# Attention's second chunk of maxima: zero-padded queries against the projected keys, and 8 of its 42 steps placed at the end of the projections

## Chip, cores, metric

The kernel runs on all 8 NeuronCores of one Trainium2 chip, one image of a batch of 8 on each core, with no exchange between them. The metric is the device time in microseconds (us) of the slowest core.

## What is computed

The reference is a chain of three layers on an activation of 8 x 56 x 56 x 64: a group norm with a relu-squared similarity "convolution", then a conformer block, then a mixture of experts. The change touches only the self-attention inside the conformer block:

```python
def _mhsa(x, ...):                      # x: (B, T=3136, D=64), 4 heads of 16
    h = _ln(x, a_ng, a_nb)
    q, k, v = split(h @ qkv_w.T + qkv_b)
    scores = einsum('bhqd,bhkd->bhqk', q, k) * hd ** (-0.5)
    attn = softmax(scores + bias[None], axis=-1)   # bias: relative position
    o = einsum('bhqk,bhkd->bhqd', attn, v)
    return o @ out_w.T + out_b
```

## The kernel before

Each core works through the program in blocks; a barrier over all engines stands between two blocks. Two of them matter here.

**The projections' block** computes a feed-forward layer and norms, and then, for seven pieces (`kc`, 448 columns each) of the 3136 positions, the projected queries and keys. TensorE writes a piece's queries (even `u`) and keys (odd `u`) to PSUM (`project`); ScalarE copies each twice, as float16 into `Q4` (the buffer Z2) or `K4` (the buffer G), counted by `qk_hi`, and as float32 into one of four slots of `F4`, counted by `qk_copied`; GpSimd subtracts the one from the other to get the low parts `LO4` (L949), counted by `low_ready`. ScalarE waits before it writes slot `u % 4` until the subtraction of `u - 4` is done. In the layout of `Q4` and `K4` head h has the 32 rows from 32 h. When all is projected, DMAs on SyncE's and GpSimd's queues rearrange the high and low parts into `QB` and `KB` (96 rows per head, two more rows for the maxima): `scatter`, L938. These are the buffers that the scores read.

The softmax needs an upper bound of each query's row beforehand, which is subtracted within the score matmul. Queries are taken in seven chunks `m` of 192, 384 and then five times 512 (`AWIDTHS`). For each chunk a row of **max steps** runs: `pe_max_step` makes two 128 x 448 score tiles on TensorE into one of two pairs of PSUM banks, and `dve_max_step` takes their maximum over the columns on VectorE (L743) and then frees the pair (`max_read`). Chunk 0 has 21 steps, chunk 1 has 42, chunk 2 has 56. Chunk 0's steps stand in the projections' block, on zero-padded queries `QM` (one head's 32 rows filled, the other 96 zero) against `K4`. After the last step four small VectorE instructions (`dve_max_of_chunk`, L751 to L757) and `pe_max_rows` turn the maxima into rows of `QB`.

**The attention block** begins on TensorE with a wait for all of those DMAs (`high_landed`, `low_landed`). ScalarE begins with a table load (L1086), VectorE with `dve_lone_heads` (L1062 to L1068, which make the queries `QP` for chunks 2 and on). Then chunk i runs over 25 key tiles j. Per tile TensorE issues four groups of scores (L1020, one per head, four 32-key matmuls each), one group of value products (L990) from three tiles back, and the max steps of chunk i + 1; ScalarE takes the exponentials (L1058). The order within a tile is the string `01aV2bc3`: scores of heads 0 and 1, slot a, values, scores 2, slots b and c, scores 3. `steps_at` spreads the steps of chunk i + 1 evenly over the 63 slots a, b, c of the first 21 tiles, and gives the last four tiles the first steps of chunk i + 2 (`ahead`). Chunk 1's steps, all 42 of which run in chunk 0 of the attention, read 96 rows of `QB` and `KB`.

Of the kernel before, what the change touches and what calls it, by code (L numbers as in the profile page):

```python
# [11 lines left out]
F16 = mybir.dt.float16  # L12
# [14 lines left out]
HEADS, HD = 4, 16  # L27
QC = 448
NQC = T // QC
AWIDTHS = [192, 384, 512, 512, 512, 512, 512]  # L30
NAC = len(AWIDTHS)
AT0 = [sum(AWIDTHS[:i]) for i in range(NAC + 1)]
# [12 lines left out]
SCORE_ROWS = 32  # L45
MROW = 3 * SCORE_ROWS
# [30 lines left out]
def build(nc, x, tables, trig, iota, sel, params, dw, w_conv, w_f1u, w_f1d, w_f2u, w_f2d,  # L77
          wqk, wv, wo, w_pw1, w_pw2, w_gate, b_gate, w_e1, w_e2, w_e3, out):
    with ExitStack() as ctx:
        def sb(name, shape, dt=F32):  # L80
            return ctx.enter_context(nc.sbuf_tensor(name, shape, dt))
# [35 lines left out]
        QB = sb("QB", [128, HEADS, T], F16)  # L117
# [35 lines left out]
        Q4, K4 = HI4  # L153
        F4 = prf[:, 0:4 * QC].rearrange("p (a n) -> p a n", a=4)
        LO4 = [XHL[:, part, :] for part in range(2)]
        QM = prf[:, 2 * FB * CH:2 * FB * CH + HEADS * AWIDTHS[0] // 2].bitcast(F16).rearrange("p (h n) -> p h n", h=HEADS)
        XM = sb("XM", [ATILE, QT * HEADS, 32], F16)
        pmx = sb("pmx", [ATILE, QT * HEADS, NQC])
        mx = sb("mx", [ATILE, QT * HEADS])
# [13 lines left out]
        def isem(name):  # L173
            return sem(name)
# [13 lines left out]
        up_ready, silu_ready, down_ready, u_ready = isem("up_ready"), isem("silu_ready"), isem("down_ready"), isem("u_ready")  # L188
        feat_ready, qk_ready, qk_hi, qk_copied, low_ready, v_ready, v_copied, v_zeroed = [
            isem(n) for n in ("feat_ready", "qk_ready", "qk_hi", "qk_copied", "low_ready", "v_ready", "v_copied", "v_zeroed")]  # L190
        qm_zeroed, qm_ready, lone_set, qp_ready = isem("qm_zeroed"), isem("qm_ready"), isem("lone_set"), isem("qp_ready")
        high_landed, low_landed = isem("high_landed"), isem("low_landed")
        st_ready, exp_ready, o_part, o_copied = [isem(n) for n in ("st_ready", "exp_ready", "o_part", "o_copied")]
# [501 lines left out]
        def steps_of(m):  # L695
            return NQC * steps_per_kc(m)
# [10 lines left out]
        def max_column(m, t, h):  # L707
            return HEADS * t + (h if m < 2 else 2 * (h % 2) + h // 2)

        def pe_max_step(pe, m, p):  # L710
            g = steps_before(m) + p
            kc, n = divmod(p, steps_per_kc(m))
            keys, bank = slice(QC * kc, QC * (kc + 1)), 3 + 2 * (g % 2)

            if m == 2 and p == 0:
                pe.wait_ge(qp_ready, 2)
            pe.wait_ge(max_read[g % 2], g // 2 + 1)

            def operands(h, queries):
                if m == 1:  # L720
                    return QB[0:MROW, h, queries], KB[0:MROW, h, keys]
                if m:
                    rows = slice(2 * SCORE_ROWS * (h // 2), 2 * SCORE_ROWS * (h // 2 + 1))
                    return QP[rows, h % 2, queries], K4[rows, keys]
                return QM[:, h, queries], K4[:, keys]

            if n < HEADS // 2 * full_tiles(m):
                t, pair = divmod(n, 2)
                for e in range(2):
                    q, k = operands(heads_of(m, pair)[e], slice(AT0[m] + ATILE * t, AT0[m] + ATILE * (t + 1)))  # L730
                    mm = pe.matmul(ps[:, bank + e, 0:QC], q, k, start=True, stop=True)  # L731
            else:
                for h in range(HEADS):
                    half = slice(HTILE * (h % 2), HTILE * (h % 2 + 1))
                    q, k = operands(h, slice(AT0[m + 1] - HTILE, AT0[m + 1]))
                    mm = pe.matmul(ps[half, bank + h // 2, 0:QC], q, k, start=True, stop=True)
            mm.then_inc(max_ready, 1)
# [8 lines left out]
        def dve_max_of_chunk(dve, m):  # L746
            n, steps = max_columns(m), steps_before(m + 1)
            for slot in range(2):

                dve.wait_ge(max_read[slot], 1 + (steps + 1 - slot) // 2)  # L750
            dve.tensor_reduce(mx[:, 0:n], pmx[:, 0:n, :], AX.X, ALU.max).then_inc(mstep, 1)  # L751
            dve.wait_ge(mstep, m * 4 + 1)
            dve.tensor_scalar(mx[:, 0:n], mx[:, 0:n], -1.0 / MSCALE, None, ALU.mult).then_inc(mstep, 1)
            dve.wait_ge(mstep, m * 4 + 2)
            dve.tensor_copy(XM[:, 0:n, 0], mx[:, 0:n]).then_inc(mstep, 1)
            dve.wait_ge(mstep, m * 4 + 3)
            dve.tensor_tensor(XM[:, 0:n, 1], mx[:, 0:n], XM[:, 0:n, 0], ALU.subtract).then_inc(mstep, 1)  # L757

        def pe_max_rows(pe, m, bank):

            pe.wait_ge(mstep, m * 4 + 4)
            for h in range(HEADS):
                out_rows = slice(32 * h, 32 * h + 32)
                for t in range(full_tiles(m)):
                    mm = pe.matmul(ps[out_rows, bank, ATILE * t:ATILE * (t + 1)], XM[:, max_column(m, t, h), :], ident16[:, :],
                                   start=True, stop=True)
                if half_tile(m):
                    half = slice(HTILE * (h % 2), HTILE * (h % 2 + 1))
                    mm = pe.matmul(ps[out_rows, bank, AWIDTHS[m] - HTILE:AWIDTHS[m]], XM[half, HEADS * full_tiles(m) + h // 2, :],
                                   ident16[half, half], start=True, stop=True)  # L770
            mm.then_inc(mrow_ready, 1)
# [7 lines left out]
        with nc.Block() as block:  # L779
# [8 lines left out]
            @block.tensor  # L788
            def _(pe):
                def project(i):  # L790

                    pe.wait_ge(norm_ready, NCH * LN_A + min((QC * (i + 1) - 1) // CH + 1, NCH))
                    for part in range(2):
                        u = 2 * i + part
                        if u >= 2:

                            pe.wait_ge(qk_copied, u - 1)
                        pe.matmul(ps[:, QKBANK[part], 0:QC], wqk_sb[:, part, :], hS[:, QC * i:QC * (i + 1)],
                                  start=True, stop=True).then_inc(qk_ready, 1)

                def project_values(g):

                    if g >= 2:
                        pe.wait_ge(v_copied, g - 1)
                    for j in range(4 * g, min(4 * g + 4, KT)):
                        mm = pe.matmul(ps[:, VBANK[g % 2], 128 * (j % 4):128 * (j % 4) + 128], hS[:, key0(j):key0(j) + 128], wv_sb[:, :], start=True, stop=True)
                    mm.then_inc(v_ready, 1)

                pe_norm_pair(pe, LN_T, X, Z, CS["ffn1"], ready2=norm_ready)
                pe_ffn(pe, 0, LN_F1, f1u, f1d)  # L810

                pe_norm_pair(pe, LN_MHSA, U, Z, CS["mhsa"], u_ready, 0, norm_ready, NCH * LN_MHSA)


                project(0)
                project(1)

                pe.wait_ge(norm_ready, NCH * (LN_A + 1))
                pe.wait_ge(qm_ready, HEADS)
                for kc in range(NQC):  # L820

                    pe.wait_ge(qk_hi, 2 * (kc + 1))
                    for n in range(PER_KC):
                        pe_max_step(pe, 0, PER_KC * kc + n)
                        if n < 2 and 2 * kc + n + 2 < NQC:
                            project(2 * kc + n + 2)
                        for g, step in enumerate(VALUES_AFTER):
                            if step == PER_KC * kc + n:
                                project_values(g)

                pe.wait_ge(qk_copied, 2 * NQC)
                pe_max_rows(pe, 0, QKBANK[0])

            @block.scalar
            def _(act):
# [47 lines left out]
            def _(dve):  # L883
# [47 lines left out]
                for p in range(steps_of(0)):  # L931
                    dve_max_step(dve, 0, p)
                dve_max_of_chunk(dve, 0)

            def scatter(queue, dst, k, src, landed):

# [4 lines left out]
            @block.gpsimd  # L941
            def _(pool):
                pool.memset(QM[:, :, :], 0.0).then_inc(qm_zeroed, 1)
                pool.memset(V[0:KDUP, KT - 1, :], 0.0).then_inc(v_zeroed, 1)
                for u in range(2 * NQC):
                    cols = slice(QC * (u // 2), QC * (u // 2 + 1))
                    pool.wait_ge(qk_hi, u + 1)
                    pool.wait_ge(qk_copied, u + 1)
                    pool.tensor_tensor(LO4[u % 2][:, cols], F4[:, u % 4, :], HI4[u % 2][:, cols], ALU.subtract).then_inc(low_ready, 1)  # L949

                pool.wait_ge(low_ready, 2 * NQC)
                for dst, k, src in ((KB, 1, LO4[1]), (QB, 2, LO4[0])):
                    scatter(pool, dst, k, src, low_landed)
# [9 lines left out]
        with nc.Block() as block:  # L963
# [11 lines left out]
            def turn(i):  # L975

                return KT - TURN_TILES

            def ahead(m):

                return steps_of(m - 1) * (KT - turn(m - 2)) // KT if 2 <= m < NAC else 0

            def pe_values(pe, i, k):
# [730 lines left out]
```

## Time and profile before

| | |
|---|---|
| median of 3 runs | 979.61 us (979.19 to 980.27) |
| the profiled execution, own time | 982.83 us |
| its span (slowest core, core 5) | 980.9 us, so 1.9 us lie around it |
| spans of the 8 cores | 971.3 to 980.9 us |
| TensorE / VectorE / ScalarE / GpSimd busy | 91% / 72% / 66% / 14% |
| chunk 0's first score to chunk 1's last max step (core 5) | 266.37 to 313.34 us |

A page of the profile lists busy times by engine and by line; the trace behind it gives each instruction's start and duration. PE is TensorE, DVE is VectorE, ACT is ScalarE, POOL is GpSimd, SP is SyncE. In a row of the timeline the words in brackets are the idle time of the engine just before it and what ended it. Neighbouring instructions of one kind are merged into one row (x4). PEclk is TensorE's granted clock as a share of 2.4 GHz: 0.50 is 1.2 GHz.

### The profile page before, as it was taken

The numbers are of one execution on the slowest core, as the hardware profiler recorded it, in microseconds if no ns is written. First come the engines' busy times: TensorE is split into PE (matmuls) and PEld (weight loads), VectorE is DVE, ScalarE is ACT, GpSimd is POOL, SyncE is SP. The second block draws the span as 40 slices with busy tenths as digits, with TensorE's granted clock in tenths as the row PEclk, the third lists the DMA queues.
The fourth block names the chain that finished last, engine by engine and source line by source line (L and its number), as shares of the span: only waits on it lengthen the run. The fifth ranks groups of instructions, "written<-read, shape, count | busy, mean of one in ns | idle before, by whom it ended". The sixth has DMA issues, their size and how long they took to land. (4 is left out here: it accounts for less than half of the span.)

```text
span 980.9 us, 19570 instructions; the slowest of 8 cores (971.3 to 980.9 us)
## 1 busy us (share of the span) xinstructions
PE 892.9 (91%) x7992; PEld 328.9 (34%) x7992; DVE 702.8 (72%) x997; ACT 649.7 (66%) x1267; POOL 136.8 (14%) x128
## 2 busy tenths in 40 slices
PE   4989999898598998998999999999898998899998
PEld 3433333333333332222222222223244433333333
DVE  2676777647699898998988989840069647877775
ACT  3545655775345768888888887899963476566654
POOL 0597000006000000000000000000100001334433
PEclk9998999998789999999999999999998998999999
DMA  8000000001700000000000000000000000000000
GB/s 205 2 1 1 1 1 1 0 1 26 172 1 2 1 3 1 1 2 1 2 2 1 1 2 1 2 2 2 2 0 1 1 1 1 1 11 6 6 6 10
DMA packets 10393, 11.91 MB, mean 12 GB/s; under 512 B 7904, under 2 KB 8736, under 8 KB 10144
## 3 DMA queue, kind: packets, MB, share of 16 engines
q1 hardware_dynamic: 9632, 8.41, 3.8%
q0 software_dynamic: 384, 1.61, 0.7%
q8 instruction: 63, 1.03, 0.4%
q10 hardware_dynamic: 288, 0.66, 0.3%
q14 instruction: 26, 0.21, 0.1%
HBM read 5.05 MB, written 0.80 MB: 6 GB/s over the span
## 5 line engine op out<-in xcount | busy, mean ns | idle before, releaser
L1058 ACT ACTIVATE PR<-ps 128x512 f32<-128x512 f32 (+2 forms) x700 | 333.5, 637 | 96.8 <-PE ps L1020 93.5
L743 DVE TENSOR_REDUCE pmx<-ps 128x2 f32<-128x896 f32 x343 | 356.2, 1086 | 50.1 <-PE ps L731 47.1
L1020 PE MATMUL ps<-QB,KB 98*32 98x512 f16 (+2 forms) x2800 | 202.4, 360 | 20.6 <-DMA KB<-G 8.6
L990 PE MATMUL ps<-PR,V 128*32 128x512 f32 (+2 forms) x1400 | 165.6, 547 | 1.1 <-ACT PR L1058 1.1
L452 DVE TENSOR_TENSOR PR<-PR 128x784 f32<-128x784 f32 x100 | 100.2, 1042 | 40.9 <-ACT PR L534 40.8
L534 ACT ACTIVATE PR<-ps 128x784 f32<-128x784 f32 x100 | 77.6, 823 | 61.5 <-PE ps L407 61.1
L1020 PEld LDWEIGHTS ps<-QB,KB 98*32 98x32 f16 x2800 | 62.1, 95 | 164.5 <-ACT PR L1058 101.7
L731 PE MATMUL ps<-G,hall 64*128 64x448 f16 x560 | 92.4, 360 | 11.4 <-DVE pmx L743 11.3
L1265 ACT ACTIVATE PR<-ps 128x448 f32<-128x448 f32 x112 | 61.1, 547 | 51.2 <-PE ps L1215 50.3
L1296 DVE TENSOR_TENSOR PR<-PR,ps 128x448 f32<-128x448 f32 x112 | 69.3, 621 | 33.1 <-ACT PR L1265 33.1
L426 PE MATMUL ps<-PR,V 128*64 128x392 f32 x400 | 79.2, 515 | 4.7 <-DVE PR L452 4.6
L1215 PE MATMUL ps<-XHL,e_hi 64*128 64x448 f16 x448 | 72.8, 358 | 0.4 <-DVE V L1438 0.4
L1575 POOL TENSOR_SCALAR X<-X,par 128x392 f32<-128x392 f32 x4 | 5.1, 1287 | 460.6 <-POOLq L963 460.6
L1309 POOL TENSOR_TENSOR PR<-PR 128x448 f32<-128x448 f32 x48 | 54.6, 1137 | 100.1 <-DVE PR L1285 100.1
L731 PEld LDWEIGHTS ps<-G,hall 64*128 64x128 f16 x560 | 24.8, 93 | 114.5 <-DVE pmx L743 57.1
L407 PE MATMUL ps<-XHL 64*128 64x392 f16 x600 | 60.8, 332 | 0.9 <-PEq L245 0.9
L1135 PE MATMUL ps<-PR,e 128*64 128x448 f32 x224 | 55.3, 572 | 4.1 <-DVE PR L1285 4.1
L1215 PE MATMUL ps<-XHL,e_lo 64*128 64x448 f16 x224 | 50.3, 355 | 0.0
L1072 DVE COPY XHL<-ps 128x512 f32<-128x512 f32 (+2 forms) x7 | 4.4, 622 | 58.7 <-PE ps L990 58.7
L990 PEld LDWEIGHTS ps<-PR,V 128*32 128x32 f32 x1400 | 35.3, 110 | 28.6 <-ACT PR L1058 12.8
L407 PEld LDWEIGHTS ps<-XHL 64*128 64x128 f16 x600 | 25.3, 95 | 44.8 <-ACT PR L534 26.0
L574 PE MATMUL ps<-QB,tab 128*128 128x392 f32 x80 | 35.1, 521 | 4.6 <-DVE QB L610 2.7
(223 smaller groups left out, 894.7 us busy)
## 6 DMA issues: line engine op xcount, KB each, us to landing
QB<-Z SPq DMA_DIRECT2D x8, 196.0 KB, 6.6
KB<-G SPq DMA_DIRECT2D x8, 196.0 KB, 8.2
KB<-in_w_e SPq DMA_DIRECT2D x2, 512.0 KB, 8.7
xt<-in_x SPq DMA_DIRECT2D x2, 392.0 KB, 6.8
KB<-XHL POOLq DMA_DIRECT2D x4, 196.0 KB, 6.7
QB<-XHL POOLq DMA_DIRECT2D x4, 196.0 KB, 9.5
out<-V SPq DMA_DIRECT2D x7, 112.0 KB, 2.0
tab<-in_tables ACTq DMA_DIRECT2D x1, 576.0 KB, 4.2
```

What stands on the lines that cost most here:

```text
L407: mm = pe.matmul(ps[:, 2 * s + h, 0:CH], XHL[rows, key_part, key0(j):key0(j) + 128], XHL[rows, part, ds(i * CH + HALF * h, CH)], start=(t ...
L426: mm = pe.matmul(ps[64 * h:64 * h + 64, 6 + i % 2, 0:CH], T0[:, k, :], SM[:, n % NSM, CH * h:CH * (h + 1)], start=(k == 0), stop=(k == KT ...
L452: dve.tensor_tensor(SM[:, n % NSM, :], r, r, ALU.mult).then_inc(simsq_ready, 1)
L534: act.activation(RL[:, n % RELU_SLOTS, :].rearrange("p (h n) -> p h n", h=2), ps[:, 2 * s:2 * s + 2, 0:CH], ACT.Relu).then_inc(relu_ready, 1)
L731: mm = pe.matmul(ps[:, bank + e, 0:QC], q, k, start=True, stop=True)
L743: dve.tensor_reduce(pmx[:, 2 * n:2 * n + 2, kc:kc + 1], ps[:, 3 + 2 * (g % 2):5 + 2 * (g % 2), 0:QC], AX.X, ALU.max).then_inc(max_read[g % ...
L990: mm = pe.matmul(ps[32 * h:32 * h + 32, 7, 0:w], V[:, k, 32 * h:32 * h + 32], PR[:, k % PV_SLOTS, h, 0:w], start=(k == 0), stop=(k == KT - 1))
L1020: mm = pe.matmul(ps[KEY_TILE * q:KEY_TILE * (q + 1), score_bank(i, n), 0:AWIDTHS[i]], KB[0:MROW + 2, h, keys], QB[0:MROW + 2, h, chunk(i)] ...
L1058: act.activation(PR[:, j % PV_SLOTS, h, 0:AWIDTHS[i]], ps[:, score_bank(i, n), 0:AWIDTHS[i]], ACT.Exp).then_inc(exp_ready, 1)
L1215: mm = pe.matmul(ps[:, 2 * s + k, 0:QC], w[rows, e, :], XHL[rows, part, ds(i * QC, QC)], start=(n == 0), stop=(n == len(terms) - 1))
L1265: act.activation(SL[:, e % NH, :], ps[:, 2 * hidden_slot(i, e), 0:QC], ACT.Silu).then_inc(gsilu_ready, 1)
L1296: dve.tensor_tensor(HB[:, e % NH, :], SL[:, e % NH, :], ps[:, 2 * hidden_slot(i, e) + 1, 0:QC], ALU.mult).then_inc(hid_ready, 1)
```

## The change

Chunk 1's max steps read new operands: `QM1`, zero-padded queries of chunk 1 (columns 192 to 576 of `Q4`), kept in a part of `PR` that chunk 0 leaves free, and `K4` as it is projected. So they no longer need the DMAs. GpSimd fills `QM1`: a memset at the block's start, and four copies of 32 x 384 behind the subtraction of u = 5. With `FIRST_AHEAD = 8` eight of the 42 steps move into the projections' block: two ahead of `pe_max_rows` of chunk 0 and six behind it on TensorE, all eight behind `dve_max_of_chunk` of chunk 0 on VectorE. `ahead(1)` is 8 then, so that `steps_at` spreads 34 instead of 42 steps over the 63 slots.

```diff
+        QM1 = PR[:, 4, :, AWIDTHS[0]:AWIDTHS[0] + AWIDTHS[1] // 2].bitcast(F16)
...
+        FIRST_AHEAD = 8
...
+            if m == 1 and p == 0:
+                pe.wait_ge(qm1_ready, HEADS)
...
                 if m == 1:
-                    return QB[0:MROW, h, queries], KB[0:MROW, h, keys]
+                    return QM1[:, h, queries.start - AT0[1]:queries.stop - AT0[1]], K4[:, keys]
...
+                for p in range(2):
+                    pe_max_step(pe, 1, p)
                 pe.wait_ge(qk_copied, 2 * NQC)
                 pe_max_rows(pe, 0, QKBANK[0])
+                for p in range(2, FIRST_AHEAD):
+                    pe_max_step(pe, 1, p)
...
                 dve_max_of_chunk(dve, 0)
+                for p in range(FIRST_AHEAD):
+                    dve_max_step(dve, 1, p)
...
+                pool.memset(QM1, 0.0).then_inc(qm1_zeroed, 1)
...
+                    if u == 5:
+                        pool.wait_ge(qm1_zeroed, 1)
+                        pool.wait_ge(low_ready, u + 1)
+                        for h in range(HEADS):
+                            rows = slice(SCORE_ROWS * h, SCORE_ROWS * (h + 1))
+                            pool.tensor_copy(QM1[rows, h, :], Q4[rows, AT0[1]:AT0[2]]).then_inc(qm1_ready, 1)
+                            pool.wait_ge(qm1_ready, h + 1)
...
             def ahead(m):
+                if m == 1:
+                    return FIRST_AHEAD
```

TensorE, first tiles of attention chunk 0, before (L1020 are scores, L731 a max step's matmuls, two to a step, L990 the values):

```order
L1020 MATMUL ps<-QB,KB 32x192 x12
L731 MATMUL ps<-KB,QB 128x448 x4
L1020 MATMUL ps<-QB,KB 32x192 x16
L731 MATMUL ps<-KB,QB 128x448 x4
L1020 MATMUL ps<-QB,KB 32x192 x16
L731 MATMUL ps<-KB,QB 128x448 x4
L1020 MATMUL ps<-QB,KB 32x192 x12
L990 MATMUL ps<-PR,V 32x192 x4
```

The same place in the changed kernel, from the end of the projections on (line numbers there: L737 max steps, L771 and L775 the max rows, L1042 scores):

```order
L771 MATMUL ps<-ident,XM 32x128
L775 MATMUL ps<-ident,XM 32x64
L737 MATMUL ps<-G,PR 128x448 x12
L785 UNCONDITIONAL_BRANCH
L1096 UNCONDITIONAL_BRANCH
L1042 MATMUL ps<-QB,KB 32x192 x12
L737 MATMUL ps<-G,PR 128x448 x2
L1042 MATMUL ps<-QB,KB 32x192 x12
L737 MATMUL ps<-G,PR 128x448 x2
L1042 MATMUL ps<-QB,KB 32x192 x4
```

Six steps stand ahead of the block's closing branch now, and the first tile has one step in place of two. On VectorE, at the same boundary, before:

```order
L743 TENSOR_REDUCE pmx<-ps 128x2 x21
L757 TENSOR_TENSOR XM<-mx,XM 128x6
L779 UNCONDITIONAL_BRANCH
L1068 TENSOR_SCALAR hall<-Z,lone 128x3136 x2
L743 TENSOR_REDUCE pmx<-ps 128x2 x42
```

and in the changed kernel:

```order
L749 TENSOR_REDUCE pmx<-ps 128x2 x21
L763 TENSOR_TENSOR XM<-mx,XM 128x6
L749 TENSOR_REDUCE pmx<-ps 128x2 x8
L785 UNCONDITIONAL_BRANCH
L1090 TENSOR_SCALAR hall<-Z,lone 128x3136 x2
L749 TENSOR_REDUCE pmx<-ps 128x2 x34
```

Eight reductions have moved ahead of the barrier and of `dve_lone_heads`. On GpSimd, among the subtractions of the changed kernel (Z is the buffer of the queries' high parts, G that of the keys'; the copies' PR is `QM1`):

```order
L962 TENSOR_TENSOR XHL<-PR,G 128x448
L968 COPY PR<-Z 32x384 x4
L962 TENSOR_TENSOR XHL<-PR,Z 128x448
```

The four copies stand between the sixth and the seventh subtraction; before, those two were neighbours.

## Rows read from the trace of the kernel before

**Rows 1.** The profile's page: span, and busy time by engine.

```profile
span 980.9 us, 19570 instructions; the slowest of 8 cores (971.3 to 980.9 us)
PE 892.9 (91%) x7992; PEld 328.9 (34%) x7992; DVE 702.8 (72%) x997; ACT 649.7 (66%) x1267; POOL 136.8 (14%) x128
```

**Rows 2.** Stretches: length, busy PE, PEld, DVE, ACT, POOL; PEclk, DMA share, GB/s.

```profile
255.60:266.40 10.80, 1.25 (x12) 0.76 (x12) 3.01 (x12) 3.03 (x7) 0.00 (x0) 0.68 0.84 177
266.40:276.30 9.90, 9.66 (x83) 3.55 (x84) 6.27 (x6) 4.10 (x15) 0.00 (x0) 0.50 0.01 2
276.30:310.00 33.70, 31.64 (x462) 11.65 (x464) 33.46 (x33) 16.60 (x64) 0.00 (x0) 1.00 0.01 2
```

**Rows 3.** Timeline of the slowest core around the attention block's start.

```profile
259.88 1.28 ACT L1086 ACT_TABLE_LOAD   x1 [0.72 <-PEq L779]
260.53 1.98 DVE L1068 TENSOR_SCALAR hall<-Z,lone 128x3136 f16<-128x3136 f16 x2
266.37 0.67 PE L1020 MATMUL ps<-QB,KB 98*32 98x192 f16 x12 [8.60 <-DMA KB<-G]
266.83 0.78 ACT L1058 ACTIVATE PR<-ps 128x192 f32<-128x192 f32 x3 [5.67 <-PE ps L1020]
```

**Rows 4.** Timeline of DVE, projections and first tiles of chunk 0.

```profile
222.88 3.94 DVE L930 COPY PR<-Z 32x192 f16<-32x192 f16 x4
255.57 0.20 DVE L751 TENSOR_REDUCE mx<-pmx 128x6 f32<-128x42 f32 x1
256.22 0.18 DVE L757 TENSOR_TENSOR XM<-mx,XM 128x6 f16<-128x6 f32 x1
...
267.94 2.09 DVE L743 TENSOR_REDUCE pmx<-ps 128x2 f32<-128x896 f32 x2 [5.43 <-PE ps L731]
276.30 24.68 DVE L743 TENSOR_REDUCE pmx<-ps 128x2 f32<-128x896 f32 x24 [0.92 <-PE ps L731]
```

**Rows 5.** Timeline of PE: a projections' step; chunk 0's tiles 1, 2, 4, 16, 17, 21.

```profile
242.25 0.54 PE L731 MATMUL ps<-G,PR 128*128 128x448 f16 x2 [0.78 <-DVE pmx L743]
...
268.58 1.14 PE L1020 MATMUL ps<-QB,KB 98*32 98x192 f16 x16
269.65 1.68 PE L731 MATMUL ps<-KB,QB 96*128 96x448 f16 x4
271.26 1.14 PE L1020 MATMUL ps<-QB,KB 98*32 98x192 f16 x16
...
276.75 0.43 PE L1020 MATMUL ps<-QB,KB 98*32 98x192 f16 x12
...
301.52 0.43 PE L1020 MATMUL ps<-QB,KB 98*32 98x192 f16 x12
302.43 0.55 PE L731 MATMUL ps<-KB,QB 96*128 96x448 f16 x2
303.16 0.55 PE L731 MATMUL ps<-KB,QB 96*128 96x448 f16 x2 [0.18 <-DVE pmx L743]
303.64 0.43 PE L1020 MATMUL ps<-QB,KB 98*32 98x192 f16 x12
...
311.88 0.43 PE L1020 MATMUL ps<-QB,KB 98*32 98x192 f16 x12
```

**Rows 6.** Timelines of POOL and ACT in the projections; POOL's casts by form.

```profile
231.97 1.03 POOL L949 TENSOR_TENSOR XHL<-PR,G 128x448 f16<-128x448 f32 x1 [0.46 <-ACT PR L877]
237.77 0.54 ACT L877 ACTIVATE PR<-ps 128x448 f32<-128x448 f32 x1
L492 POOL CAST ident<-tab 128x128 f16<-128x128 f32 x1 | 0.3, 291 | 0.1
L493 POOL CAST sel<-KB 128x1024 f16<-128x1024 f32 x1 | 1.7, 1665 | 0.1
```

**Rows 7.** Timeline of core 2 (span 973.6 us) at the same boundary.

```profile
250.44 0.20 DVE L751 TENSOR_REDUCE mx<-pmx 128x6 f32<-128x42 f32 x1
260.00 0.67 PE L1020 MATMUL ps<-QB,KB 98*32 98x192 f16 x12 [7.36 <-DMA KB<-G]
```

More of the change, by code:

```diff
@@ L190, in build @@
             isem(n) for n in ("feat_ready", "qk_ready", "qk_hi", "qk_copied", "low_ready", "v_ready", "v_copied", "v_zeroed")]
+        qm1_zeroed, qm1_ready = isem("qm1_zeroed"), isem("qm1_ready")
         qm_zeroed, qm_ready, lone_set, qp_ready = isem("qm_zeroed"), isem("qm_ready"), isem("lone_set"), isem("qp_ready")
```

## The prediction

> **What bounds the kernel now.** I read the page first: TensorE is busy 91% of 980.9 us, VectorE 72% [rows 1]. That average says nothing about the place of the change, so I took the busy times by stretch, then the timeline of the two blocks. Three stretches of core 5, the slowest, matter [rows 2].
>
> From 255.6 to 266.4 nobody computes much: TensorE is busy 1.25 of 10.8 us, VectorE 3.01, and DMA has 0.84 of its time. The timeline tells what ends this gap: the first scores start at 266.37 after 8.60 us of waiting, released by the last of the rearranging DMAs [rows 3]. Those DMAs wait only for projected queries and keys, not for any max step.
>
> From 266.4 to 276.3 TensorE's clock is granted at 0.50 (1.2 GHz) and TensorE is busy 9.66 of 9.90 us, VectorE only 6.27: TensorE bounds these tiles. A tile with its two max steps takes 2.68 us (268.58 to 271.26) [rows 5]. After 276.3 the clock is granted at 1.00 [rows 2].
>
> From 276.3 to 310 the clock is full. VectorE is busy 33.46 of 33.70 us and its reductions stand end to end, 24 in 24.68 us, 1.03 us each [rows 2, 4]. TensorE looks busy too (31.64), but its second step of a tile starts 0.73 us after the first (302.43, 303.16), while the work behind that second step starts 0.48 us after it (303.64), and the row names VectorE as the releaser [rows 5]. So about 0.25 us of each tile is waiting for VectorE. The tiles from 276.75 to 311.88 are 17 in 35.13 us, 2.07 each: two reductions [rows 5].
>
> **What the change costs and saves.** *The gap.* VectorE ends the chain of chunk 0's maxima at 256.22 + 0.18 = 256.40 [rows 4]. Eight reductions at 1.03 us end at 264.64. TensorE feeds them: its `pe_max_rows` waits for the same 256.40 as before, with two steps already done ahead, and a step takes it 0.48 us at full clock or 1.68 / 2 = 0.84 at half [rows 5], both under 1.03. ScalarE was let through the barrier 0.72 us after its last instruction [rows 3]; I take 0.72 for VectorE too, so the attention block opens at 265.36 in place of 259.88. Then:
>
> - TensorE still waits for the DMAs until 266.37: no loss, 1.0 us of cover left.
> - ScalarE's table load (1.28) ends at 266.64; its first exponential was at 266.83 [rows 3]: no loss, 0.2 us of cover left.
> - `dve_lone_heads` (short memsets, then two products of 1.98 us together) ended at 262.51, 2.63 us after the opening. It ends at 267.99 now; the first reduction was at 267.94 [rows 3, 4]: no loss, and no cover left.
>
> Other cores have less. Core 2 goes from its chain to its first score in 9.56 us, core 5 in 10.80 [rows 3, 4, 7]; there ScalarE would be ready at 250.44 + 0.83 + 8.24 + 0.72 + 1.28 = 261.51, against a first exponential 0.46 us after 260.00: 1.05 us late. The slowest core decides, so I charge 0.3 us.
>
> *Chunk 0 of the attention.* 34 steps on 63 slots give 8 tiles with one step and 13 with two. VectorE needs 34 x 1.03 = 35.0 us for 21 tiles, 1.67 each. TensorE without the wait needs 2.12 - 0.25 = 1.87 us for a two-step tile (301.52 to 303.64) and 1.87 - 0.48 = 1.39 for a one-step tile: (13 x 1.87 + 8 x 1.39) / 21 = 1.69. The two nearly tie. The steps are spread so that two PSUM pairs can even them out; I take 1.72. If they evened out nothing, each one-step tile would take 1.39 and each two-step tile 2.07: 1.81.
>
> The half-clock part I keep until 276.3, since TensorE is again idle for over 3 us (about 263 to 266.4). A one-step tile there is 2.68 - 0.84 = 1.84. Tiles 0 to 3 have 1, 2, 1 and 2 steps. Before, tile 0 took 2.21 (266.37 to 268.58) and tile 4 began at 276.75; with 0.84 less in tiles 0 and 2 it begins at 275.1, and at 276.3 about 0.4 of tile 4 is done. Left are 16.6 tiles x 1.72 = 28.6 us. Tile 21 begins at 276.3 + 28.6 = 304.9, against 311.88: 7.0 us earlier. With 1.67 it is 7.9, with 1.81 5.5.
>
> *The operands.* A step on zero-padded queries against `K4` took 0.54 us in the projections, one on `QB` and `KB` 0.55 [rows 5]: nothing.
>
> *Tiles 21 to 24 and all later chunks* keep their steps: nothing.
>
> *GpSimd.* The memset of `QM1` runs at the block's start, some 45 us before GpSimd's first subtraction: nothing. The four copies (32 x 384, float16) are the one price that the trace does not show. Nearest from below: a cast of 128 elements per row 0.291 us. One of 1024 took 1.665, so a straight line gives 0.68 at 384, and 2.7 us for four. From above: VectorE's own copies of 32 x 192 for `QM`, 3.94 us for four, made while GpSimd subtracted [rows 4]; at twice the length that is 7.9 us. I take 2.7. They begin at 233.0, when u = 5 is subtracted. ScalarE's copy of u = 10 (237.77) waits for the subtraction of u = 6, 1.03 us long [rows 6]. So 237.77 - 1.03 - 233.0 = 3.7 us of copies are hidden by GpSimd's lead. Beyond that each microsecond delays the projections, and with them the DMAs and the whole kernel. At 2.7: nothing. At 7.9: 4.2 us.
>
> On these copies the Trainium skill ("GPSIMD Engine Reference", section 8, Key points) says that GpSimd shares its SBUF interfaces with VectorE and contends with VectorE's two-port modes or two-input instructions. VectorE's copies beside GpSimd's subtractions (0.98 us for 192 elements per row) would agree. In the stretch of the new copies VectorE only reduces from PSUM, so by that rule the copies would run at their own speed and the sum keeps 7.0; by the 0.98 row it would be 2.8.
>
> Sum: -7.0 + 0.3 = **-6.7 us**. The profiled execution took 982.83 us (span 980.9 and 1.9 around it), so a like one would take 976.1. The median of the three runs is 979.61, 3.2 us lower; the saving is the same: **972.9 us**.
>
> **Rivals.** *TensorE is the bound of chunk 0* (chance 0.14). For: it is busy 94% of the stretch. Against: the 0.25 us per tile. If only its own time for eight steps were saved, that is 8 x 0.48 = 3.8 us: 975.8. A page's rule bears on which engine to believe: the Trainium skill ("Perfetto Trace Analysis", section Identifying the Most-Contended Engine) calls matmul busy time a poor measure and prefers weight-load busy time, here 11.65 of 33.70 us; the trace agrees so far as TensorE's 94% holds waits.
>
> *The copies hold up the projections* (0.07): 7.9 us of copies leave 2.5 us of the saving, 977.1.
>
> *The clock stays full over the gap* (0.06), since TensorE now works until 263. For: it fell only within the idle gap before (0.68 on its mean). Against: TensorE would be busy less than half of that time and still idle 3 us. Then 21 x 1.69 to 1.72 us replace 45.5: 9.4 to 10.0 less, 969.9 with the late start.
>
> *Slower: the clock comes back later* (0.06). TensorE has fewer matmuls per tile while it is at half speed. A tile there averages (13 x 2.68 + 8 x 1.84) / 21 = 2.36 us against 1.72, so each further microsecond at 0.50 costs 1 - 1.72 / 2.36 = 0.27 us. The saving is gone when it lasts 25 us longer; with half clock through the rest of chunk 0, 16.6 x 0.64 = 10.6 us are lost: 983.5. Against: TensorE stays almost fully busy at half speed with either number of steps. As a rule of its own, the Trainium skill ("TensorE: Matmul & The Clock Gate", Part 1) has the slow clock as the default, which activity releases.
>
> *No change* (0.05): the start of chunk 1 waits for something else and gives the time back. I see no such wait; the maxima of chunk 1 would come earlier too.
>
> **Numbers.** My forecast, a start still set by the DMAs and a chunk 0 at 1.67 to 1.81 us per tile, has 0.62; its own range is 5.0 to 8.0 us less, 971.6 to 974.6. The range out to the copies at their dear end and the full clock at the other is 969.8 to 977.2. What a measurement here can tell from no change is 0.2%, 2 us. Faster: 0.62 + 0.14 + 0.07 + 0.06 = 0.89; same 0.05; slower 0.06.
>
> **What would show it.** VectorE: eight reductions end to end after the chain, ending some 9.1 us after its start. TensorE's first scores still released by a DMA, 10.8 us after that start on a core like core 5, with the granted clock at 0.50. The four copies in under 3.7 us and ScalarE's copy of u = 10 not waiting for GpSimd. In chunk 0, at full clock, tiles of some 1.72 us, and VectorE no longer end to end. From chunk 1's first tile on the same as before. I am wrong if the first scores are released by the barrier, if the copies take over 3.7 us, or if a tile at full clock takes over 1.85 us.

## The result, and the profile after

The changed kernel takes 970.5 us (median of 4 runs, 969.96 to 973.64) against 979.4 us for the kernel before on the same chip (979.01 to 980.27). The ratio is 0.9915, with a 95% interval of 0.9892 to 0.9937: 8.3 us less by the ratio, 6.2 to 10.6 by its interval. The forecast was 6.7 us less, 972.9 us.

The page of the profiled execution, its slowest core again core 5, to be set beside [rows 1]:

```profile
span 971.8 us, 19577 instructions; the slowest of 8 cores (963.6 to 971.8 us)
PE 890.6 (92%) x7992; PEld 327.3 (34%) x7992; DVE 703.2 (72%) x997; ACT 650.1 (67%) x1267; POOL 140.8 (14%) x133
```

TensorE's busy time is 2.3 us less (890.6 against 892.9), so most of the 9.1 us by which this core's span is shorter was its idle time. The same three stretches as in [rows 2] (length, busy time of PE, PEld, DVE, ACT and POOL, PEclk, DMA share, GB/s): from the chain of chunk 0's maxima to the first scores, on to the rise of the clock, and then at full clock:

```profile
253.30:264.10 10.80, 5.66 (x23) 1.54 (x22) 10.07 (x19) 3.05 (x7) 0.00 (x0) 0.78 0.88 183
264.10:273.00 8.90, 8.75 (x80) 2.60 (x80) 6.50 (x7) 4.09 (x15) 0.00 (x0) 0.50 0.01 2
273.00:297.00 24.00, 24.00 (x384) 9.35 (x382) 23.03 (x23) 15.02 (x56) 0.00 (x0) 1.00 0.01 2
```

The first has the same 10.8 us as before, but VectorE is busy for 10.07 of them in place of 3.01. The timeline of this boundary, to be set beside [rows 3, 4]:

```profile
253.29 0.20 DVE L757 TENSOR_REDUCE mx<-pmx 128x6 f32<-128x42 f32 x1
254.03 8.19 DVE L749 TENSOR_REDUCE pmx<-ps 128x2 f32<-128x896 f32 x8
262.50 1.28 ACT L1108 ACT_TABLE_LOAD   x1 [5.62 <-PEq L785]
263.15 1.98 DVE L1090 TENSOR_SCALAR hall<-Z,lone 128x3136 f16<-128x3136 f16 x2
264.13 0.67 PE L1042 MATMUL ps<-QB,KB 98*32 98x192 f16 x12 [3.04 <-DMA KB<-G]
264.60 0.78 ACT L1080 ACTIVATE PR<-ps 128x192 f32<-128x192 f32 x3 [0.81 <-PE ps L1042]
```

The eight reductions stand end to end and end at 262.22, the block opens at 262.50, and TensorE still waits for the last DMA until 264.13. The chain to the first scores takes 10.84 us; it was 10.80.

TensorE and VectorE in chunk 0 at full clock, to be set beside [rows 5]:

```profile
273.22 0.43 PE L1042 MATMUL ps<-QB,KB 98*32 98x192 f16 x12
...
279.74 0.43 PE L1042 MATMUL ps<-QB,KB 98*32 98x192 f16 x12
279.85 8.24 DVE L749 TENSOR_REDUCE pmx<-ps 128x2 f32<-128x896 f32 x8 [0.17 <-PE ps L737]
...
295.17 0.43 PE L1042 MATMUL ps<-QB,KB 98*32 98x192 f16 x12
```

From 273.22 to 295.17 there are 13 tiles, 1.69 us each; they were 2.07.

GpSimd's copies and ScalarE's copy of u = 10, to be set beside [rows 6]:

```profile
231.47 2.18 POOL L968 COPY PR<-Z 32x384 f16<-32x384 f16 x4
233.74 1.03 POOL L962 TENSOR_TENSOR XHL<-PR,Z 128x448 f16<-128x448 f32 x1
235.49 0.54 ACT L887 ACTIVATE PR<-ps 128x448 f32<-128x448 f32 x1
```

The four take 2.18 us, and the next subtraction ends 0.7 us ahead of the copy that needs it.

One core tells too little here, since TensorE's clock falls and rises at other moments in each core. For all kernels I therefore read four times from the timelines of all eight cores: the start of the chain of chunk 0's maxima (the first reduction into `mx`), the first score, the start of the chain of chunk 1's maxima, and the first copy of an output chunk (L1072 before). The means over the cores of the profiled execution, in us, and the ratio to the kernel before on the same chip with its 95% interval. The kernels of the rows below "changed" are described with the experiments. The fourth column holds the rest of the program behind the first copy, and in brackets how much of it the clock was at 0.50:

| kernel | chain 0 to first score | first score to chain 1 | chain 1 to first copy | first copy to end (of it at 0.50) | mean span | ratio |
|---|---|---|---|---|---|---|
| before | 10.36 | 47.28 | 13.90 | 650.5 (8.7) | 975.1 | |
| changed | 10.48 | 38.73 | 14.36 | 649.6 (4.6) | 966.4 | 0.9915 (0.9892 to 0.9937) |
| changed, again | 10.20 | 39.36 | 14.27 | 649.4 (4.1) | 965.9 | 0.9935 (0.9911 to 0.9959) |
| operands only | 10.40 | 45.67 | 14.53 | 651.3 (9.8) | 974.8 | 0.9994 (0.9979 to 1.0009) |
| 64 rows | 10.23 | 52.64 | 13.65 | 651.5 (9.6) | 981.2 | 1.0125 (1.0087 to 1.0164) |
| 4 moved | 10.13 | 41.57 | 14.07 | 651.2 (11.3) | 970.1 | 0.9937 (0.9920 to 0.9954) |
| 12 moved | 13.64 | 36.88 | 13.53 | 651.2 (10.8) | 969.1 | 0.9947 (0.9928 to 0.9966) |
| copies three times | 9.57 | 40.42 | 14.24 | 651.1 (9.8) | 972.7 | 0.9999 (0.9985 to 1.0013) |
| filled, all | 10.78 | 36.64 | 14.14 | 650.2 (7.3) | 962.6 | 0.9873 (0.9853 to 0.9894) |
| filled, gap | 10.75 | 36.63 | 13.76 | 651.6 (12.3) | 965.7 | 0.9916 (0.9900 to 0.9933) |
| filled, short | 10.56 | 36.84 | 13.95 | 651.1 (8.6) | 963.6 | 0.9893 (0.9870 to 0.9916) |
| before, filled | 10.69 | 45.41 | 14.31 | 651.2 (9.2) | 973.4 | 0.9981 (0.9963 to 0.9999) |

Nearly the whole gain of the change lies in one column: 47.28 to 38.73 is 8.55 us, the mean span fell by 8.7. The forecast had 7.0 for it. A chain that starts 0.2 us later and the columns beside it cost 0.8 us, and behind the first copy 0.9 come back, where the changed kernel spent 4.6 us at half clock in place of 8.7. That last gain is luck as far as the table shows: the kernels with 4 and with 12 moved steps spent 11.3 and 10.8 us there. Over all cores of the table's kernels, 96 in all, the time behind the first copy follows 648.1 us plus 0.31 us for each microsecond at 0.50 (correlation 0.98).

In microseconds from the first score, the clock came back to 1.00 (read from stretches of one microsecond) after 9.7 to 14.3 in the eight cores before, 11.0 on the mean, and after 3.7 to 10.0 in the changed kernel, 5.9 on the mean; in the second profile of the changed kernel it was 3.6 to 11.6, 7.5 on the mean. Core 1 of the changed kernel is one of the early ones (columns as in [rows 2]):

```profile
264.90:268.80 3.90, 3.90 (x34) 1.10 (x34) 2.89 (x3) 1.88 (x7) 0.00 (x0) 0.51 0.00 0
268.80:297.00 28.20, 27.93 (x454) 11.07 (x454) 27.36 (x28) 17.75 (x67) 0.00 (x0) 1.00 0.01 2
```

So the question for the experiments was what brings the clock back sooner: the wider operands, whose cost I had set to nothing (theory A), or the work that TensorE now has in the gap (theory B).

### The profile page after: what moved, and what is told of

It reads as the page before. It is cut to its first block and busy times, and to the rows that moved or that the text cites. A ratio compares the mean times of both kernels' runs of the same rounds, so it can differ in the third digit from the quotient of the medians.

```text
span 971.8 us, 19577 instructions; the slowest of 8 cores (963.6 to 971.8 us)
## 1 busy us (share of the span) xinstructions
PE 890.6 (92%) x7992; PEld 327.3 (34%) x7992; DVE 703.2 (72%) x997; ACT 650.1 (67%) x1267; POOL 140.8 (14%) x133
## 3 DMA queue, kind: packets, MB, share of 16 engines
q8 instruction: 63, 1.03, 0.4%
## 5 line engine op out<-in xcount | busy, mean ns | idle before, releaser
L1042 PE MATMUL ps<-QB,KB 98*32 98x512 f16 (+2 forms) x2800 | 203.6, 362 | 14.8 <-ACT QB L782 7.2
L1042 PEld LDWEIGHTS ps<-QB,KB 98*32 98x32 f16 x2800 | 62.4, 95 | 158.2 <-ACT PR L1080 107.9
L737 PE MATMUL ps<-G,hall 64*128 64x448 f16 x560 | 93.1, 363 | 11.2 <-DVE pmx L749 10.9
L1287 ACT ACTIVATE PR<-ps 128x448 f32<-128x448 f32 x112 | 61.0, 546 | 50.4 <-PE ps L1237 49.4
L737 PEld LDWEIGHTS ps<-G,hall 64*128 64x128 f16 x560 | 24.9, 93 | 115.4 <-DVE pmx L749 56.4
```

Source lines behind the costliest of these rows:

```text
L1042: mm = pe.matmul(ps[KEY_TILE * q:KEY_TILE * (q + 1), score_bank(i, n), 0:AWIDTHS[i]], KB[0:MROW + 2, h, keys], QB[0:MROW + 2, h, chunk(i)] ...
```

## The experiments

**The operands without any moved step.**

```diff
-        FIRST_AHEAD = 8
+        FIRST_AHEAD = 0
...
-                for p in range(2):
-                    pe_max_step(pe, 1, p)
```

> The new operands and their copies without any moved step (FIRST_AHEAD = 0): 42 steps on 63 slots again, on 128 rows in place of 96. In the changed kernel the clock came back 3.7 to 9.9 us after the first scores, before the change 9.6 to 14.3 us. Theory A (the wider operands let the clock come back sooner): it comes back after about 4 us here too, each earlier microsecond at full clock is worth 0.23 us (tiles of 2.07 in place of 2.68), so first score to the end of chunk 1's maxima takes about 45.5 us in place of 47.2 and the kernel about 1.5 us less than before. Theory B (the steps that TensorE does in the gap bring it back sooner): nothing changes, 47.2 us, clock back after 10 us, time as before.

The ratio is 0.9994 (0.9979 to 1.0009): no change in time. The stretch that the operands touch did change: 45.67 us in place of 47.28, and the clock came back 3.7 to 9.5 us after the first score, 5.2 on the mean. Core 5 by stretches (columns as above), to the clock's rise and behind it:

```profile
263.00:266.80 3.80, 3.68 (x34) 1.39 (x35) 2.09 (x2) 1.88 (x7) 0.00 (x0) 0.51 0.00 0
266.80:297.00 30.20, 27.93 (x408) 10.27 (x405) 29.71 (x30) 14.73 (x58) 0.00 (x0) 1.00 0.01 2
```

VectorE's timeline on the same core, from the clock's rise on:

```profile
267.07 15.44 DVE L749 TENSOR_REDUCE pmx<-ps 128x2 f32<-128x896 f32 x15 [0.44 <-PE ps L737]
```

TensorE did nothing more in the gap than before (1.24 us there), so theory B doesn't explain the early return; theory A foretold it, and its 45.5 us. VectorE is end to end again once the clock is up, as before. What A had wrong is that the 1.6 us reach the end: 0.6 are given back right behind (14.53 against 13.90), where the clock fell in six of eight cores instead of four, and 0.8 behind the first copy (651.3 against 650.5), with 1.1 us more at half clock.

**Only 64 rows of the array per step.**

```diff
-                    return QM1[:, h, queries.start - AT0[1]:queries.stop - AT0[1]], K4[:, keys]
+                    rows = slice(2 * SCORE_ROWS * (h // 2), 2 * SCORE_ROWS * (h // 2 + 1))
+                    return QM1[rows, h, queries.start - AT0[1]:queries.stop - AT0[1]], K4[rows, keys]
```

> The changed kernel, but each of chunk 1's steps reads only the 64 rows of the array that hold its two heads (the other 64 are zero anyway, so the same numbers come out); 8 steps moved as before. The two matmuls of a step share their rows, so they should still take 0.55 us together at full clock. Theory A (rows of the operands): the clock comes back late again, 10 us or more after the first scores, and first score to end of maxima takes about 40.0 us in place of 38.0 to 40.3; kernel about 1.5 us slower than the changed one, some 972. Theory B (work in the gap): the same as the changed kernel, 970.5, clock back after about 4 us in most cores.

Slower than the kernel before: 1.0125 (1.0087 to 1.0164). In six cores the clock came back 34 to 36 us after the first score, in two after 59. Core 0 in four stretches from its first score:

```profile
263.00:273.00 10.00, 9.76 (x92) 2.98 (x92) 7.86 (x12) 5.23 (x17) 0.00 (x0) 0.50 0.01 2
273.00:283.00 10.00, 10.00 (x103) 3.40 (x96) 6.17 (x6) 4.17 (x16) 0.00 (x0) 0.50 0.00 0
283.00:298.80 15.80, 15.80 (x160) 5.38 (x162) 9.53 (x9) 6.18 (x24) 0.00 (x0) 0.50 0.01 2
298.80:310.00 11.20, 11.10 (x178) 4.16 (x170) 11.09 (x12) 7.13 (x27) 0.00 (x0) 1.00 0.01 2
```

A max step of that kernel in core 0's timeline, and the value products ahead of it:

```profile
281.76 0.86 PE L1013 MATMUL ps<-PR,V 128*32 128x192 f32 x8
282.71 0.92 PE L738 MATMUL ps<-G,PR 64*128 64x448 f16 x2
283.68 1.09 DVE L750 TENSOR_REDUCE pmx<-ps 128x2 f32<-128x896 f32 x1 [1.17 <-PE ps L738]
```

TensorE has no idle time from 273 to 298.8, and the clock stays at 0.50 all the same. A step takes it 0.92 us, the same as a step of the changed kernel at half clock (0.93), and VectorE waits for it. The edit takes rows out of the array and nothing else, so here the rows are shown as the cause. Theory A had the sign right and the size far too small (40.0 us expected, 52.64 measured). Theory B is wrong: TensorE has the same work in the gap as in the changed kernel, and the clock comes back far later. With 64, 96 and 128 rows in the max steps the clock was back at the earliest after 34, 9.7 and 3.6 us. Chunk 2's max steps are on 64 rows in every kernel, and run at 1.00 (from 320 to 370 us on core 5 of the changed kernel); there the two matmuls of a step start 4 ns apart on different halves of the rows and take 0.36 us together, where those of this experiment stand on the same 64 rows, one behind the other.

**Four moved steps, and twelve.** The edit is `FIRST_AHEAD = 4`, and 12.

> The changed kernel with 4 steps moved in place of 8: 38 on 63 slots. At full clock a tile needs VectorE 38 x 1.03 / 21 = 1.86 us and TensorE 21 x 1.87 - 4 x 0.48 over 21 = 1.78, so about 1.88. If the moved steps give the gain each with VectorE's 1.03 us, half of the forecast's 7.0 us is kept: first score to end of maxima about 43.5 us with a late clock, 42 with an early one, kernel at about 975. TensorE works about 4 us less in the gap than with 8: by theory B the clock then comes back later than in the changed kernel, by theory A just as soon.

Four: 0.9937 (0.9920 to 0.9954), 6.2 us less by the ratio, where the expected 975 stood for 4.4. First score to chain 1 is 41.57, near the 42 expected with an early clock: from 45.67 with none, four steps bring 4.1 us and the next four 2.8 (38.73; 2.2 by the second profile's 39.36). The first four pay VectorE's 1.03 each; the less that the next four bring fits the two bounds of a tile, which nearly tie at eight. The clock came back after 3.7 to 9.7 us in all eight cores, about as in the changed kernel.

> The changed kernel with 12 steps moved. VectorE ends 4.1 us later in the projections' block, beyond the cover: with 8 the block opened 1.6 us ahead of the first scores and ScalarE's table load ended 0.8 us ahead of its first exponential. So the first scores come about 2.5 us later (13.0 us after the chain of chunk 0's maxima in place of 10.5), released by the barrier and not by the DMA, and the first exponential 3.3 us later. In chunk 0 TensorE bounds at 21 x 1.87 - 12 x 0.48 = 33.5 us, 1.9 less than with 8, more than VectorE's 30.9. Net about 1 us slower than the changed kernel, 971.5. If VectorE still were the bound of chunk 0, 4.1 us would come off it and 12 would be 1.6 us faster than 8.

Twelve, the timeline of core 1:

```profile
254.55 12.30 DVE L749 TENSOR_REDUCE pmx<-ps 128x2 f32<-128x896 f32 x12
...
267.13 1.28 ACT L1108 ACT_TABLE_LOAD   x1 [9.73 <-PEq L785]
267.42 0.67 PE L1042 MATMUL ps<-QB,KB 98*32 98x192 f16 x12 [1.71 <-PEq L785]
268.42 1.98 ACT L1080 ACTIVATE PR<-ps 128x192 f32<-128x192 f32 x7
```

The first scores are now released by the opening of the block and not by a DMA, 13.64 us after the chain on the mean, 3.2 later than with 8. Chunk 0 gives back 1.85 of it (36.88), the 1.9 that TensorE's bound foretold, and not the 4.1 of a kernel that VectorE bounds. The clock was a second difference: it came back after 7.2 to 8.0 us, 7.8 on the mean, against 5.9 in the changed kernel, so the 1.85 is not TensorE's bound alone. The mean span is 2.7 us longer than the changed kernel's, more than the 1 us expected, partly because chunk 1 took 1.1 us more there (its copies 64.33 us apart on the mean, against 63.23). The ratio is 0.9947 (0.9928 to 0.9966). By time alone four, eight and twelve steps are not told apart, since these intervals overlap with both of the changed kernel's; the stretches tell them apart.

**GpSimd's copies three times over.**

```diff
-                        for h in range(HEADS):
+                        for k in range(3 * HEADS):
+                            h = k % HEADS
```

> The changed kernel with GpSimd's four copies into QM1 done three times over. They took 2.18 us, so 6.5 us now, 2.8 more than the 3.7 us that the prediction found hidden. If that lead is right, ScalarE's copy of u = 10 waits for GpSimd, the chain of chunk 0's maxima and the first scores come 2.8 us later, and the kernel takes some 973.3 us. If GpSimd's lead is longer, or the wait falls elsewhere, nothing changes: 970.5.

Core 1's timeline, GpSimd's copies and the work behind them:

```profile
230.15 6.67 POOL L969 COPY PR<-Z 32x384 f16<-32x384 f16 x12
237.96 0.54 ACT L887 ACTIVATE PR<-ps 128x448 f32<-128x448 f32 x1 [2.78 <-POOL XHL L962]
238.65 2.39 PE L804 MATMUL ps<-hall,wqk_sb 96*128 96x448 f32 x4 [2.26 <-ACT PR L887]
```

One microsecond behind that, by stretches:

```profile
240.00:241.00 1.00, 1.00 (x3) 0.29 (x2) 0.00 (x0) 0.65 (x2) 1.00 (x2) 0.50 0.00 0
```

The wait is where the prediction put it, and 2.78 us long (2.44 to 3.70 over the cores): 6.67 us of copies less the 3.7 that are hidden would be 3.0. But it costs more than itself. TensorE idles 2.26 us, its clock falls to 0.50 in seven of eight cores, and the projection behind the wait runs slower: the chain of chunk 0's maxima starts at 257.4 on the mean in place of 253.3 and 252.6 in the two profiles of the changed kernel, 4.1 and 4.8 us later. Core 6, where the clock did not fall there, has the earliest chain of the eight, at 256.2. The ratio 0.9999 (0.9985 to 1.0013) says that the whole gain is gone; 973.3 us was expected.

This run also limits what the rows explain. It has the operands and the moved steps of the changed kernel, and yet the clock came back only 9.0 to 10.7 us after the first score, 10.1 on the mean. On core 1, whose first score is at 267.06:

```profile
274.00:275.00 1.00, 1.00 (x6) 0.20 (x8) 0.63 (x2) 0.42 (x2) 0.00 (x0) 0.50 0.00 0
278.00:279.00 1.00, 1.00 (x26) 0.39 (x22) 1.00 (x2) 0.33 (x1) 0.00 (x0) 1.00 0.00 0
```

First score to chain 1 is 40.42 accordingly. So 128 rows allow an early return and do not secure it.

**The changed kernel again, and with its idle times filled.** The filling matmuls read constant weights and write PSUM banks that nobody reads; all results stay as they are.

```diff
+        def pe_fill(pe, bank, count):
+            for _ in range(count):
+                pe.matmul(ps[:, bank, 0:QC], ident16[:, :], e_hi[:, :, :].rearrange("p e n -> p (e n)")[:, 0:QC], start=True, stop=True)
...
                 pe.wait_ge(norm_ready, NCH * (LN_A + 1))
+                pe_fill(pe, 2, 12)
                 pe.wait_ge(qm_ready, HEADS)
...
                 for p in range(2, FIRST_AHEAD):
                     pe_max_step(pe, 1, p)
+                    pe_fill(pe, 1, 2)
...
+                pe_fill(pe, 0, 8)
                 pe.wait_ge(high_landed, 16 * 4 * HEADS)
```

> The changed kernel once more, on the same chip as the three others of this set, to tell the 6.7 us of the forecast from the 8.9 that were measured. From the parts: the moved steps 6.9 us (45.7 us with wide operands alone against 38.7 for the first score to the end of the maxima), the wide operands 1.6 us (47.3 against 45.7), less 0.6 for a clock that falls more often behind chunk 0: 7.9 us less than before, ratio 0.992.

The changed kernel measures 0.9935 (0.9911 to 0.9959) this time. The parts that I added up gave 0.992; both intervals hold that, and both hold the forecast's 0.9932.

> The changed kernel with idle times of TensorE filled by matmuls on all 128 rows into PSUM banks that nobody reads: 12 while it waits for the copies of QM (2.5 us idle near 225), two behind each of the six moved steps, 8 ahead of the wait for the DMAs. If the low clock is what costs the time there, the clock stays at 1.00 from 220 to the end of chunk 0; the queries' and keys' projection saves about 1.5 us and chunk 0 0.28 us for each of its 4 to 10 us at half clock, 1 to 2.5 us: about 967.5. If the matmuls get in the way of the steps (a step and its two take TensorE 0.37 + 0.37 us at full clock, but 1.5 at half, above VectorE's 1.03), the eight reductions are no longer end to end and the first scores come later: 972 or more.

Core 1 by stretches, the gap and the first tiles of chunk 0:

```profile
251.00:262.00 11.00, 9.01 (x49) 3.45 (x46) 10.26 (x21) 3.29 (x7) 0.00 (x0) 1.00 0.86 183
262.00:280.00 18.00, 17.73 (x284) 7.05 (x284) 17.64 (x19) 11.69 (x44) 0.00 (x0) 1.00 0.01 2
```

Its timeline at the same place (L716 is the fill):

```profile
251.97 8.07 DVE L753 TENSOR_REDUCE pmx<-ps 128x2 f32<-128x896 f32 x8
260.36 1.67 PE L716 MATMUL ps<-e_hi,ident 128*128 128x448 f16 x8 [1.33 <-PEq L789]
261.96 0.48 PE L1048 MATMUL ps<-QB,KB 98*32 98x192 f16 x12
```

The clock stays at 1.00 from 216 us to the chain of chunk 1's maxima in all eight cores, and the eight reductions are still end to end, so the fill doesn't stand in their way. First score to chain 1 is 36.64 us, within 0.1 us in all cores, 2.1 to 2.7 less than in the changed kernel. The chain of chunk 0 starts at 250.8 on the mean, 1.8 to 2.5 us earlier. The ratio is 0.9873 (0.9853 to 0.9894), 967.7 us: faster than both kernels, 0.6% below the changed one on the same chip.

> As the run that fills all idle times, without the 12 matmuls near 225. The clock falls near 225 as before and stays at 1.00 over the gap and chunk 0: some 1 to 2.5 us less than the changed kernel, 969. The difference of the two is what the low clock costs in the projections, about 1.5 us.

0.9916 (0.9900 to 0.9933), with the same 36.63 us and a chain 0 at 253.0. So filling the gap alone gives the 2 us in chunk 0, and the half clock near 225 is worth another 2.2 us by the start of the chain (1.5 expected). By the ratios the two kernels are 4.2 us apart; 1.4 of it lies behind the first copy, with 12.3 us at half clock against 7.3. Against the changed kernel's 0.9935 filling the gap alone is 1.9 us, and the intervals overlap, so as a time this is not shown. The first scores came 10.72 us after the chain in almost every core: eight filling matmuls outlast the DMA in some.

> As the run that fills all idle times, with 4 in place of 8 filling matmuls ahead of the wait for the DMAs. With 8 the first scores came 10.72 us after the chain of chunk 0's maxima in every core, so the fill set that time and no longer the DMAs, which let them start 9.6 to 11.0 us after it in the changed kernel. With 4 the DMAs should set it again, some 0.4 us less on the mean; clock still at 1.00 through the gap and chunk 0. Ratio to before 0.987, the same as with 8 within what can be told. If four are too few and the clock falls, chunk 0 takes 38 us again in place of 36.6.

With four ahead of the wait it is 10.19 to 10.94, 10.56 on the mean, so the DMAs set it again, and the clock stays up. The ratio, 0.9893 (0.9870 to 0.9916), does not tell it from eight: the 0.2 us are too little for that.

**The kernel before, filled.** 12, 8 and 26 filling matmuls, no other edit.

> The kernel before, not changed but for filling matmuls: 12 near 225, 8 behind the max rows of chunk 0, 26 ahead of the wait for the DMAs. No step is moved and the old operands stay. If the low clock costs the kernel before what it cost the changed one, the clock stays at 1.00 and first score to end of maxima takes 21 tiles at VectorE's 2.07 us and some 1.5 behind them, 45.0 us in place of 47.3; with 1.5 to 2.2 us in the projections the kernel is 3.5 to 4.5 us faster than before, ratio 0.996. That would leave some 8 us to the moved steps alone against the run with fillings and steps (0.9873).

0.9981 (0.9963 to 0.9999), half of what I expected. The fill did what it should in the projections (chain 0 at 251.8 on the mean, 1.3 us earlier). But the clock fell once for 3.4 us in every core around the end of the projections, and in five of eight it fell again 4 to 6 us after the first score, on the 96-row operands, with two steps per tile. First score to chain 1 is 44.3 to 44.4 us in the three cores where the clock held and 45.4 to 46.5 in the others. Against the fully filled changed kernel (36.64) the moved steps with the wide operands are worth 8.8 us of that stretch. Where both have the clock at 1.00 throughout, in those three cores, it is 7.7 us: this is what the eight steps and the operands are worth without the clock's part.

## Why the prediction came out as it did

The forecast of 6.7 us less met 8.3 by the ratio (6.2 to 10.6), and 6.4 in the second measurement of the changed kernel (4.0 to 8.7).

*The first scores are still set by the DMAs.* Right: 10.48 us from the chain to the first score on the mean, 10.36 before. The barrier was cheaper than the 0.72 us that I took: the block opened 0.28 us after VectorE's end (262.22, 262.50). So ScalarE had 0.8 us of cover, not 0.2. Twelve steps show the limit from the other side.

*Eight steps off VectorE, 7.0 us in chunk 0.* Right in place and size. Between the operands alone (45.67) and the changed kernel (38.73) lie 6.94 us, 6.3 with its second profile (39.36). Tiles at full clock took 1.69 us; I had taken 1.72, for bounds of 1.67 (VectorE) and 1.69 (TensorE).

*GpSimd's copies are hidden.* Right: 2.18 us against 2.7 taken. The lead of 3.7 us is one core's: the threefold copies give 3.9 on core 1 (6.67 - 2.78) and 3.0 to 4.2 over the cores. Of the rule on SBUF interfaces shared by GpSimd and VectorE in the Trainium skill ("GPSIMD Engine Reference", section 8, Key points), the trace bears out the side used there: beside reductions from PSUM the copies ran at 0.55 us for 384 elements, under the 0.68 of the straight line, and 3.6 times as fast per element as VectorE's own beside GpSimd's subtractions (0.98 us for 192). No run tried the copies beside a two-input instruction of VectorE.

*"The operands ... nothing".* This is the term that was mis-sized. A step takes the same time on 96 and on 128 rows (0.55 us at full clock); that part holds. But the rows change when the clock rises: the wide operands alone take 1.6 us off chunk 0 (1.0 us net of what comes right behind, and none of it at the end). With it the half-clock stretch, which I kept at 9.9 us, was 5.9 on the mean over the cores. On core 5 it was still 8.9, so there my forecast for first score to chain 1 (47.0 - 7.0 = 40.0) met 39.84. Six of the other cores came out lower, down to 37.94. This is the excess of that column over the 7.0 that I had for it (8.55). In the second profile, with the clock back after 7.5 us on the mean, the column gave 7.92. Both intervals of the ratio hold the forecast, so an excess of the whole kernel's time is not shown.

*From chunk 1 on as before.* Nearly: the clock fell behind chunk 0 in seven cores instead of four, 0.46 us on the mean, and behind the first copy the program took 0.9 us less, with 4.1 us less at half clock.

*The rivals.* That TensorE alone bounds chunk 0, with 3.8 us, is out: the steps brought 6.94. Both engines bound it by now, which is the likely reason why the second four steps brought less. That the clock stays full did not happen unaided: it fell in all cores between 256.6 and 261.9. Filled, it is worth 2.1 to 2.7 us in chunk 0, near what I had for it (9.4 to 10.0 us in all; 47.28 - 36.64 is 10.6). The slower rival, a clock that comes back later, named the right mechanism for the wrong kernel: the 64-row operands did that, at +13.9 us in this stretch against the changed kernel, more than the 10.6 that I gave for half clock through the rest of chunk 0. My price of a tile at half clock was too low: I read 2.68 and 1.84 us from the first tiles, in which no value products run yet (before, the first stand at 274.39, in tile 3, 0.64 us at half clock), and got 2.36 on the mean. On core 3 of the 64-row kernel, at 0.50 through all 21 tiles, a tile of two steps takes 3.27 us (291.97 to 295.24), and first score to chain 1 is 59.04 us, some 2.7 a tile. Even the six cores whose clock came back stand at 50.4 to 50.7 us. The Trainium skill ("TensorE: Matmul & The Clock Gate", Part 1) has the slow clock as the default that activity releases. The filled runs agree (1.00 throughout); the 64-row run adds that an engine whose rows in the trace leave no idle time (15.80 of 15.80 us) can still be at 0.50.

*Left open.* Why the clock came back after about 4 us in five cores of the changed kernel and after 8 to 10 in three, and after 9.0 us or more in all eight with the copies three times over, on the same operands. How much 128 rows bring over 96: there is one profile of the kernel before, and those with 128 rows have means from 5.2 to 10.1 us. The falls of the clock behind chunk 0, 0.8 us each, were not filled.

## What to carry to other kernels

Work that waits for nothing in an idle gap is free only up to the next engine that the gap serves: here eight steps fit under the DMAs, and twelve push the block's opening past them. Before calling an operand change free because each instruction takes the same time, look at the granted clock behind the next idle stretch: more rows in the array, even rows of zeros, brought it back sooner in most runs, and fewer kept it at half for 34 us or more. And where TensorE's clock falls in an idle gap ahead of dense work, 32 matmuls into unread banks (12, 12 and 8) were worth more here (0.6%) than the step from four or twelve moved steps to eight, which the times do not show. That is no rule: the kernel before gained 0.2% by its filling, and its clock fell again.

## What was not expected of the hardware

With all of TensorE's time busy in the trace, 64-row max steps between 32-column scores held the clock at 0.50 for 34 to 59 us from the first score. The same steps on 128 rows, the 64 more being zeros in the queries, let it rise within 3.6 to 11.6 us in every profile. A wait of 2.8 us of ScalarE on GpSimd turned into 4 to 5 us, with the clock at 0.50 behind it in seven of eight cores.
